# Reordering the fill, the hand-over to the last group and its output in an audio-tower kernel

## The diff under test

- In the fill, ScalarE reads all three centred parts of the weights one after the other, and VectorE reads the last one before it rotates group 0. The swapped projection of group 0 goes to another bank. The tokens of group 3 are made in the step before, ahead of the gated projections of group 0.
- ScalarE keeps the residuals of groups 1 and 2 too, both at the end of step 0, and that of group 0 later than before. VectorE's `early_residual` is gone. GpSimd makes the powers of group 2 after cosines and sines of group 0, and VectorE takes the gains of group 2 after the rotation.
- In the step before the last, the scores of group 6 come before the swapped projection of group 7, their sum with the bias before the second statistics, and the square after the activation of the swapped projection. GpSimd adds the output bias to the last group's residual.
- For the last group, the ones-times-bias products are gone, VectorE joins group 6 and takes its statistics before the gates, gates the second half by tile, and takes the maximum of group 5 later. TensorE transposes the output of group 5 behind the last group's output products.

```diff
@@ -175,7 +175,7 @@
         h2_ready, raw2, mean2, powin2_ready, offset2_ready, amax_ready = sems(
             "h2_ready", "raw2", "mean2", "powin2_ready", "offset2_ready", "amax_ready")
 
-        o_tile_ready, tile_joined, yn_part_ready = sems("o_tile_ready", "tile_joined", "yn_part_ready")
+        bias_added, gate_tile, o_tile_ready, tile_joined, yn_part_ready = sems("bias_added", "gate_tile", "o_tile_ready", "tile_joined", "yn_part_ready")
         xmax_part, xmax_all, gain_out, scales_ready = sems(
             "xmax_part", "xmax_all", "gain_out", "scales_ready")
         yabs_ready, split_coarse, scaled_ready, coarse_ready, sum_done, yq_ready = sems("yabs_ready", "split_coarse", "scaled_ready", "coarse_ready", "sum_done", "yq_ready")
@@ -247,6 +247,10 @@
         def scores_bank(g):
 
             return tok_ps[0] if g.last() else kv_ps[0]
+
+        def swapped_bank(g):
+
+            return kv_ps[1] if g.first() else scores_bank(g)
 
         def out_bank(j):
 
@@ -409,21 +413,17 @@
 
                 def part(j, c):
                     return mm(out_bank(j)[:, 0:D], prods[0][:, c, TILE[j]:TILE[j] + 128], prods[1][:, c, :],
-                              start=False, stop=(c == 1))
+                              start=(c == 0), stop=(c == 1))
 
                 pe.wait_ge(silu_done, 5 * G)
                 pe.wait_ge(kern_ready, G)
                 pe.wait_ge(res_ready, G)
+                pe.wait_ge(prod_ready, 2 * g.n + 1)
                 for j in range(NT):
-                    mm(out_bank(j)[:, 0:D], ones2[:, :], row2[:, R_OB:R_OB + D], start=True, stop=False)
-                pe.wait_ge(prod_ready, 2 * g.n + 1)
-                part(0, 0)
-                part(1, 0)
-                pe.wait_ge(prod_ready, 2 * g.n + 2)
-                part(0, 1).then_inc(o_tile_ready, 1)
-                part(1, 1).then_inc(o_tile_ready, 1)
-                part(2, 0)
-                part(2, 1).then_inc(o_tile_ready, 1)
+                    part(j, 0)
+                for j in range(NT):
+                    pe.wait_ge(gate_tile, j + 1)
+                    part(j, 1).then_inc(o_tile_ready, 1)
 
             def base_product(g):
                 if g.there():
@@ -457,6 +457,8 @@
 
             def transpose_tokens(g):
                 if g.there():
+                    if g.n == 1:
+                        pe.wait_ge(swp_silu, 1)
                     wait(pe, xn_ready, g.n + 1)
                     wait(pe, yT_ready, g.n - 3)
                     for j, t0 in enumerate(TILE):
@@ -465,27 +467,23 @@
 
             def step(k):
                 g = k + 1
-                if k.n != 0:
-                    base_product(g)
+                base_product(g)
+                if g.last():
+                    scores(k)
                 if g.first() or g.last():
 
 
                     if g.first():
                         pe.wait_ge(wswp_ready, 1)
-                        pe.wait_ge(wuvl_ready, 2)
                     else:
                         pe.wait_ge(wswp_ready, 2)
                         pe.wait_ge(h2_ready, G - 3)
-                    split_product(scores_bank(g)[:, 0:T], (wswp[:, 0, :], wswp[:, 1, :]),
+                    split_product(swapped_bank(g)[:, 0:T], (wswp[:, 0, :], wswp[:, 1, :]),
                                   (xnTh[g.par][:, :], xnTl[g.par][:, :]), True, True).then_inc(swp_ready, 1)
-                if k.n != 0 and not k.last():
+                if not k.last() and not g.last():
                     scores(k)
-                if k.n != -1:
+                if k.n > 0 or k.n < -1:
                     tokens(k + 3)
-                if k.n == 0:
-                    base_product(k + 1)
-                if k.n == 0:
-                    scores(k)
                 g = k + 1
                 if g.there():
 
@@ -507,6 +505,8 @@
                             last = split_product(ps[0:S, b2 * E:(b2 + 1) * E], x, [part[:, E:2 * E] for part in weights(g)],
                                                  b2 == 0 and not g.first(), b2 == 1)
                         last.then_inc(ring_ready, 1)
+                if k.n == -1:
+                    tokens(k + 4)
                 g = k + 2
                 if g.first():
                     tokens(g + 2)
@@ -535,8 +535,6 @@
                             last = mm(per_batch(kv_ps[c], b), vv[g.par][:, b, c * 128:(c + 1) * 128],
                                       per_batch(kern[g.par], b), start=True, stop=True)
                         last.then_inc(kv_ready, 1)
-                if k.last():
-                    transpose_output(k + -2)
                 g = k + 1
                 if g.last():
 
@@ -557,6 +555,7 @@
                         pe.wait_ge(wo_in, 16)
                 if g.last():
                     output_by_tile(g)
+                    transpose_output(k + -2)
                 elif g.there():
 
                     pe.wait_ge(res_ready, g.n + 1)
@@ -648,13 +647,21 @@
             act.wait_ge(rawl_ready, 1)
             swap_weights((rawh, rawl))
 
+            def positive_part(g):
+
+                wait(act, sum_ready, g.n + 1)
+                run(positive[:, :], ssum[:, :], ACT.Relu).then_inc(relu_ready, 1)
+
+            def square(g):
+
+                wait(act, relu_ready, g.n + 1)
+                run(kern[g.par][:, :], positive[:, :], ACT.Square).then_inc(kern_ready, 1)
+
             def scores_squared(g):
 
                 if g.there():
-                    wait(act, sum_ready, g.n + 1)
-                    run(positive[:, :], ssum[:, :], ACT.Relu).then_inc(relu_ready, 1)
-                    wait(act, relu_ready, g.n + 1)
-                    run(kern[g.par][:, :], positive[:, :], ACT.Square).then_inc(kern_ready, 1)
+                    positive_part(g)
+                    square(g)
 
             def residual_home(g, j):
 
@@ -662,11 +669,11 @@
 
             def kept_residual(g):
 
-                if g.there() and g.n not in (1, 2):
+                if g.there():
 
                     wait(act, resid_ready, g.n + 1)
-                    if g.n == 3:
-                        act.wait_ge(res_ready, 3)
+                    if g.n == 1:
+                        act.wait_ge(xn_ready, 2)
                     for j in range(NT):
                         last = run(residual_home(g, j), tokens_bank(g)[:, j * D:(j + 1) * D],
                                    ACT.Identity, scale=ra1[g.par][:, j:j + 1], bias=nm1[g.par][:, j:j + 1])
@@ -696,10 +703,15 @@
                         act.wait_ge(col_in, 16)
                     wait(act, p_ready, g.n - 1)
                     silu(g, 0, base[g.par][:, :], ring[g.c % 2][:, 0:T], **own_bias(g, C_BBASE))
+                if g.last():
+                    positive_part(k)
                 if g.first() or g.last():
                     act.wait_ge(swp_ready, 1 if g.first() else 2)
-                    run(bswp[g.par][:, :], scores_bank(g)[:, 0:T], ACT.Silu, **own_bias(g, C_BBASES)).then_inc(swp_silu, 1)
+                    run(bswp[g.par][:, :], swapped_bank(g)[:, 0:T], ACT.Silu, **own_bias(g, C_BBASES)).then_inc(swp_silu, 1)
+                if g.first():
+                    kept_residual(g)
                 if g.last():
+                    square(k)
                     transposed_output(k + -2)
                 g = k + 2
                 if g.there() and g.n != 1:
@@ -713,7 +725,7 @@
                         last = run(xn[g.par][:, j, :], tokens_bank(g)[:, j * D:(j + 1) * D], ACT.Identity,
                                    scale=gain[:, j:j + 1], bias=offset[:, j:j + 1])
                     last.then_inc(xn_ready, 1)
-                if not k.last():
+                if not k.last() and not (k + 1).last():
                     scores_squared(k)
                 g = k + 2
                 if g.there() and not g.first():
@@ -732,7 +744,6 @@
                     high_part(g)
                 if k.n == -2:
                     high_weights(1)
-                if k.n == -1:
                     high_weights(2)
                 g = k + 1
                 if g.last():
@@ -743,7 +754,10 @@
                         silu(g, 3 + c, uT[g.par][:, c, :], ring[(g.c + 3 + c) % 2][:, 0:T], **own_bias(g, C_BU0 + c))
                 if k.n in (2, 3):
                     magnitudes(k + -2)
-                kept_residual(k + 2)
+                if k.n == 0:
+                    kept_residual(k + 1)
+                if k.n >= 0:
+                    kept_residual(k + 2)
                 g = k + -1
                 if k.last():
 
@@ -863,8 +877,13 @@
                         nc.gpsimd.tensor_tensor(rr1[g.par][:, :], powin1[g.par][:, :], expo[:, :], ALU.pow).then_inc(pow1_ready, 1)
 
             def step(k):
-                if k.n == -1:
-                    first_powers(k + 3)
+                if (k + 1).last():
+
+                    pool.wait_ge(res_ready, G)
+                    pool.wait_ge(obias_in, 16)
+                    last_rows = h2[:, (G - 1) * NT * D:].rearrange("p (j d) -> p j d", j=NT)
```

(47 more changed lines are left out.)

## The program it belongs to

```python
# x: (32, 750, 8) -> patches (32, 92, 128)
h = patches @ W + b                                   # (32, 92, 128)

def attn(x):                                          # x = layernorm(h)
    xn = x / max(norm(x) / sqrt(128), 1e-5) * ln_g
    act = silu(xn @ uv_w.T + uv_b)
    u, v, base = act[..., :256], act[..., 256:512], act[..., 512:]
    q, k = rope(base * gamma[0] + beta[0]), rope(base * gamma[1] + beta[1])
    kernel = square(relu((q @ k.T + w_bias[idx]) / sqrt(128)))   # 92 x 92 per sequence
    return (u * (kernel @ v)) @ o_w.T + o_b + x

h = h + attn(layernorm(h))

def ffn(y):                                           # y = layernorm(h)
    # one scale for the whole of y, from its largest magnitude, and one for the weight
    y8, w8 = fp8(y * 448 / max|y|), fp8(weight * 448 / max|weight|)
    return (y8 @ w8) * (max|y| / 448) * (max|weight| / 448)

h = h + ffn(layernorm(h))
```

## Where the time went without the edit

| | before |
|---|---|
| median of 3 runs | 102.56 us |
| the profiled execution, its own time | 102.51 us |
| its span in the profile | 100.7 us |
| TensorE matmul (PE) busy | 88.3 us, 88% |
| VectorE (DVE) busy | 82.6 us, 82% |
| ScalarE (ACT) busy | 63.3 us, 63% |
| GpSimd (POOL) busy | 52.6 us, 52% |

### One profiled run, no edit

The page is one execution under the profiler, slowest core; times in us unless marked ns, Lnnn a source line. Parts: engine busy times, 40 slices in busy tenths (PEclk is TensorE's granted clock), DMA queues, the critical chain, the costliest instruction groups (busy, mean ns, idle before and its releaser), DMA issues. The chain is left out here.

```text
span 100.7 us, 2072 instructions
## 1 busy us (share of the span) xinstructions
PE 88.3 (88%) x656; PEld 79.8 (79%) x656; DVE 82.6 (82%) x282; ACT 63.3 (63%) x148; POOL 52.6 (52%) x62
## 2 busy tenths in 40 slices
PE   5894996486899999999999999899989999949970
PEld 2583893485899999999999999799979985518850
DVE  5699889559869889879879979778999888699950
ACT  3725879076149399579939938967754213897640
POOL 1597583034408966993894895794609336000000
PEclk9999999999999999999999999999999999999999
DMA  1970000014004102300500200300000000000695
GB/s 44 345 252 0 0 0 3 0 35 122 0 0 88 61 3 57 99 0 0 150 3 0 67 18 0 70 5 7 0 0 0 7 0 3 0 0 7 187 252 153
DMA packets 6476, 5.13 MB, mean 51 GB/s; under 512 B 833, under 2 KB 6337, under 8 KB 6466
## 3 DMA queue, kind: packets, MB, share of 16 engines
q1 hardware_dynamic: 6048, 4.81, 17.4%
q10 hardware_dynamic: 418, 0.20, 0.8%
HBM read 2.37 MB, written 1.51 MB: 38 GB/s over the span
## 5 line engine op out<-in xcount | busy, mean ns | idle before, releaser
L535 PE MATMUL bank<-kern,vv 92*128 92x92 f32 x128 | 15.7, 274 | 1.6 <-DVE xnTl L1118 1.2
L818 POOL TENSOR_TENSOR pcos<-base,con 128x368 f32<-128x368 f32 x8 | 7.8, 974 | 17.0 <-ACT base L636 17.0
L535 PEld LDWEIGHTS bank<-kern,vv 92*128 92x128 f32 x128 | 15.0, 192 | 2.0 <-DVE xnTl L1118 1.3
L846 POOL TENSOR_SCALAR yn<-h,mv,rr 128x128 f32<-128x128 f32 x18 | 14.2, 798 | 1.0 <-POOL rr L836 1.0
L636 ACT ACTIVATE uT<-bank 128x368 f32<-128x368 f32 x14 | 6.4, 475 | 10.2 <-PE bank L339 10.1
L836 POOL TENSOR_TENSOR rr<-powin,expo 128x3 f32<-128x3 f32 x8 | 7.2, 899 | 6.9 <-DVE powin L1022 6.9
L450 PE MATMUL bank<-wtok,xT 128*128 128x128 f32 x48 | 8.4, 319 | 2.5 <-DVE wuvl L920 2.1
L863 POOL TENSOR_TENSOR rr<-powin,expo 128x6 f32<-128x6 f32 x7 | 9.3, 1335 | 2.2 <-DVE powin L1112 2.2
L567 PE MATMUL bank<-wo,prod 128*128 128x128 f32 x84 | 10.5, 275 | 0.0
L450 PEld LDWEIGHTS bank<-wtok,xT 128*128 128x128 f32 x48 | 7.2, 224 | 4.1 <-DVE wuvl L920 2.4
L972 DVE SCALAR_TENSOR_TENSOR prod<-bank,uT 128x368 f32<-128x368 f32 x16 | 8.5, 536 | 2.4 <-PE bank L535 1.9
(11 more groups left out here) (155 smaller groups left out, 239.1 us busy)
## 6 DMA issues: line engine op xcount, KB each, us to landing
xT<-patches SPq DMA_DIRECT2D x8, 184.0 KB, 3.0
bswp<-base SPq DMA_DIRECT2D x12, 92.0 KB, 2.2
out<-h SPq DMA_DIRECT2D x7, 128.0 KB, 1.9
wuv<-uv_t SPq DMA_DIRECT2D x1, 320.0 KB, 3.2
out<-h SPq DMA_DIRECT2D x1, 224.0 KB, 2.7
out<-h SPq DMA_DIRECT2D x2, 112.0 KB, 2.4
con<-consts SPq DMA_DIRECT2D x1, 156.0 KB, 3.5
wo<-o_t SPq DMA_DIRECT2D x1, 128.0 KB, 3.1
```

Of the source, the lines that this page charges most:

```text
L535: last = mm(per_batch(kv_ps[c], b), vv[g.par][:, b, c * 128:(c + 1) * 128], per_batch(kern[g.par], b), start=True, stop=True)
L846: last = nc.gpsimd.tensor_scalar(yn[g.par][:, j, :], h2[:, (g.n * NT + j) * D:(g.n * NT + j + 1) * D], mv2[g.par][:, j, 0:1], rr2[g.par][: ...
```

## Timing with the edit

The edit saved 2.9% of the run time.

| | before | after |
|---|---|---|
| median | 102.81 us of 4 runs (102.41 to 104.15) | 99.60 us of 4 runs (99.46 to 100.14) |
| ratio after / before | | 0.971, 95% interval 0.965 to 0.977 |
| the profiled execution, its own time | 102.51 us | 99.56 us |
| its span | 100.7 us | 97.7 us |
| TensorE matmul busy | 88.3 us | 87.3 us |

The kernel is 3 us faster.

A forecast was written before the change was run, and what follows sets the result against it. TensorE was taken to set the pace, so gains come mostly from its gaps: 2.2 + 0.9 - 0.6 + 0.3 + 0.1 = 2.9 us off 102.56, predicting 99.7 us, with 8 chances in 10 between 98.8 and 101.2.

The forecast's parts named there:

- the wait of the tokens in the fill goes: Fill: group 3's tokens wait 2.13 us for the last low weights; early read and earlier tokens close it, 2.2 us gained.
- the wait of the value products of group 0 goes: Before group 0's value products: 1.2 us wait for group 2's low bits; a 1.04 us residual leaves VectorE, 0.9 us gained.
- ScalarE is late after two added residuals: ScalarE takes two residuals, 1.13 us a group, in one step; a late activation after them costs 0.6 us.
- the wait for the squared scores in step 6 shrinks: Step 6: the 0.46 us wait shrinks since the scores' sum and positive part come first, 0.3 us gained.
- the last group's statistics, gates and maxima: End: 0.67 us statistics leave the space between gates; a second maximum, 0.55 us, takes most back, 0.1 us gained.
- The strongest way to the other side: ScalarE's added 2.26 us delay activation, transposes, low bits, which pace steps; fill gap reappears, maximum adds 0.4 us: 103.0 us.

## Review

### Why the prediction was right

The time was forecast as 99.7 us and came out at 99.60 us. Four of the five terms of the forecast had the right sign, and the fifth, in the step before the last, had the wrong one; that the sum fits to 0.1 us is in part luck, as some gains were larger than forecast and one became a loss. The main cause of the outcome is the fill: VectorE now reads the low part of the last third of the projection weights at 14.51 us and not at 18.50 us, so that TensorE's tokens of group 3 no longer wait 2.13 us. With the tokens in their old place in both, the kernel took 100.91 us with that read put back behind the rotation and 99.43 us with the read left early. The early read needs ScalarE as well, whose high part of these weights now starts at 11.95 us and not at 15.92 us. Term by term, gains and losses by the lead of the landmarks (0.04 us more was lost between the scores and the value products of the last group):

| step of the prediction | forecast | measured |
|---|---|---|
| the wait of the tokens in the fill goes | 2.2 us | 2.33 us |
| the wait of the value products of group 0 goes | 0.9 us | 1.31 us |
| ScalarE is late after two added residuals | -0.6 us | -0.72 us |
| the wait for the squared scores in step 6 shrinks | 0.3 us | -0.18 us |
| the last group's statistics, gates and maxima | 0.1 us | 0.34 us |
| sum | 2.9 us | 3.08 us |

- The fill was right in size, but the prediction named two things together, the early read and the place of the tokens. With the tokens in their old place and the weights read early the kernel took 99.43 us: the place brings nothing at the end. The early read brings 1.38 us at the base projection of group 1 (19.07 to 17.69 us). The 0.85 us before that (19.92 to 19.07 us) were not in the forecast as such: GpSimd makes the cosines of group 0 ahead of the powers of group 2, so the rotation starts 0.72 us earlier, and VectorE has no residual in the fill; no run separates these two.
- The residual ahead of the low bits of group 2 was the right cause and undersized. With both residuals put back on VectorE the base projection of group 2 came 0.86 us later, just the forecast. No run isolates the other 0.45 us; the trace of the kernel before has a candidate:

```profile
23.94 0.96 POOL L827 TENSOR_TENSOR psin<-bswp,con 128x368 f32<-128x368 f32 x1 [1.78 <-DMA bswp<-base]
...
24.20 0.72 DVE L1111 TENSOR_SCALAR powin<-mv 128x3 f32<-128x3 f32 x1
```

This 128 x 3 operation of VectorE stands ahead of the low bits and took 0.72 us beside GpSimd's sines; with the residuals back but the new fill it took 0.17 us.

- ScalarE's late activation was right in cause, and forecast at 0.6 us. With one of the two residuals on VectorE at the end of the fill, where VectorE idled, the lead stayed at 3.65 us to the base projection of group 5, and the kernel took 98.84 us. In the changed kernel 0.47 us of the 0.72 us is lost in the step after the six activations, and that repeats in three variants of it that keep all six. The other 0.25 us comes two steps later and in only two of these four kernels, those in which a normalisation on GpSimd took 2.78 and not 2.36 us; it is not shown to be ScalarE's. So the move of both residuals won 0.86 us and gave back about half of it or more, and the residual of group 1 need not have gone to ScalarE at all.
- Step 6 is the step that failed. The prediction looked at one wait, of the value products for the squared scores, 0.46 us, and forecast that it would shrink. It did: counted from the base projection of group 7, the value products of group 6 start 0.26 us earlier than before. But the activation of the swapped projection was put behind the positive part, which held back GpSimd's sines, the rotation, and the scores of group 7: VectorE waited 0.86 us, TensorE 0.28 us. With the old order from the base projection to the scores of group 7 it took 5.61 us, with the new one 5.80 us, and so it is in the two kernels compared and in all six variants of them that were profiled (5.61 to 5.63 us with the old order, 5.79 to 5.80 us with the new). The second chain that ends at the same place was put back further, 1.20 us at the end of the sines, than its slack allowed.
- At the end the size was missed. The prediction let the second maximum of 0.55 us take back the gain at the gates. But GpSimd's power of 0.87 us runs at the same time, and the two maxima took 1.00 us together and ended before it did. With the part on the last group alone put into the kernel before, the stretch from the last value products to `coarse` took 9.08 us against 9.47 us, in one profile each; the times of these two kernels, 103.19 and 103.13 us, don't show it.
- The strongest way to the other side, that the chain over ScalarE would pace all steps, happened for one step and cost 0.47 us; behind it the lead held but for the 0.25 us above. ScalarE is 66% busy over the whole.

### What to carry to other kernels

When work is moved from one engine to another to clear a wait, follow the receiving engine for the next steps as well: three of the six activations here cost 0.47 us in the next step, and they could have stood in an idle stretch of the giving engine. When a wait shrinks by a reordering, follow the operation that had to step back to its own reader; here the two chains met at the same scores, and the second was put back by 1.20 us, which was more than it had to spare. And measure by landmarks that both kernels share, since a lead that is won and given back does not show in the final time, and a difference that was there before the edit acts does.

### What the runs showed of the hardware

**The clock of TensorE falls after the old fill in most runs, and in none after the new one.** In the profile of the kernel with the last group's part alone, windows over the fill (us, busy time of each engine, granted clock, DMA) show the wait and what followed it:

```profile
17.50:20.50 3.00, 1.37 (x7) 1.37 (x7) 1.57 (x4) 0.11 (x1) 0.00 (x0) 0.67 0.03 5
20.50:28.30 7.80, 7.30 (x46) 7.11 (x44) 4.88 (x16) 4.00 (x9) 3.70 (x3) 0.69 0.20 48
28.30:36.00 7.70, 7.70 (x67) 7.67 (x67) 6.08 (x25) 4.83 (x11) 3.60 (x5) 1.00 0.20 49
```

and the timeline has the same scores at both levels, 1.2 and 2.4 GHz, early and late:

```profile
19.13 1.65 PE L446 MATMUL bank<-wtok,xT 128*128 128x128 f32 x6 [2.13 <-DVE wuvl L922]
...
21.82 1.43 PE L378 MATMUL bank<-qT,kT 128*92 128x92 f32 x8
...
72.86 0.81 PE L378 MATMUL bank<-qT,kT 128*92 128x92 f32 x8
```

The mean granted clock is 0.69 in the stretch after the wait. In windows of about 1 us it is 0.50, the lower level, from 19.1 to 25.0 us and 1.00 from 26.0 us on. TensorE had been busy until 17.0 us and then idle for 2.13 us. Eight score products take 1.43 us there and 0.81 us later. A mean clock of 0.983 or less was seen in 24 of 34 runs with the old fill (15 of 24 of the kernel before, 9 of 10 with the last group's part alone) and in none of the 28 runs of the changed kernel and of the five others with its fill or most of it (lowest 0.992). The 24 runs are those of the two later sessions, where the five others ran beside them. The runs of the kernel before with the lower clock took 102.98 to 104.12 us, the others 102.26 to 102.74 us. So the change also made the kernel's time steadier, which the two profiles compared above do not show: both ran at 0.996 or more, and the kernel before kept 1.00 there through the same wait of 2.13 us. So the wait does not lower the clock each time. Whether it is the 2.13 us wait alone that lowers the clock wasn't isolated; with the late read in the new fill (a wait of 1.10 us) the clock kept to 0.997 or more in 4 runs. The Trainium skill, page "TensorE: Matmul & The Clock Gate", Part 1, says that a hardware block sets the rate by how busy the array has been of late, with two levels; the windows agree.

**Small VectorE operations stretch while GpSimd works.** The changed kernel, timeline, VectorE beside GpSimd:

```profile
13.53 0.97 POOL L832 TENSOR_TENSOR pcos<-base,con 128x368 f32<-128x368 f32 x1 [1.95 <-ACT base L635]
...
13.64 0.89 DVE L1128 TENSOR_SCALAR powin<-mv 128x3 f32<-128x3 f32 x1
...
27.08 0.99 POOL L832 TENSOR_TENSOR pcos<-base,con 128x368 f32<-128x368 f32 x1 [2.31 <-ACT base L635]
...
27.44 0.66 DVE L1048 TENSOR_SCALAR powin<-mv 128x3 f32<-128x3 f32 x1
...
36.41 0.17 DVE L1048 TENSOR_SCALAR powin<-mv 128x3 f32<-128x3 f32 x1
```

An operation on 128 x 3 elements took 0.89 and 0.66 us, ending as GpSimd's product ended (14.50 and 28.07 us), and 0.17 us where none ran. It isn't so beside every operation of GpSimd: the operation of L1128 took 0.22 us at 29.45 and at 37.94 us, in the middle of GpSimd's normalisations (29.20 to 31.98 and 37.69 to 40.05 us). Nor is it always VectorE that is held: beside the rotation's second half GpSimd's normalisation took 2.78 us and the rotation 0.59 us in two kernels, and 2.36 us and 0.80 or 0.79 us in two others. The Trainium skill, "GPSIMD Engine Reference", section "Key points", says that the two engines share SBUF interfaces and contend when VectorE runs in a two-port mode or has two SBUF inputs. The rotation of group 0, with two SBUF inputs, took 1.00 us beside GpSimd's sines and its second half 0.59 us behind them, beside GpSimd's powers, so the sines agree with the page; which mode the small operations ran in, no trace here shows.
